# Gate and up weights streamed as four plain blocks a step, their sums formed on chip by GpSimd and VectorE

## The diff under test

The blocks of the gate and up weights are cast from int32 to bf16 by DRAM-to-DRAM transfers during the attention stage (`wgb_d`, `wub_d`, one a slot), and nothing is summed there. Each gate-and-up step loads four plain blocks (512 KB a matrix) into the ring, and the five sums are formed in the ring buffer one step ahead: three on GpSimd (`weights_sums`), two on VectorE (`weights_4`, behind the multiplication `hidden(12, ...)`, and `weights_7`, behind `hidden(21, ...)`). TensorE waits for each sum. The down weights are cast by the transfer that brings them into SBUF, in the first six steps. The normalisations of the next super-chunk are spread otherwise over steps and tiles, the loads and transposes of the feed-forward input are placed otherwise (the first transposes one slot earlier), and GpSimd's sums for them (`pair_sums`) are split over three slots.

```diff
-WAT = {1: 0, 3: 1, 4: 2, 6: 3, 7: 4, 2: 5, 5: 6}
+
+WAT = {2: 0, 7: 1, 6: 2, 5: 3, 1: 4, 3: 5, 4: 6}
...
-    wc_d = nc.dram_tensor("wc_d", [2 * NST, 128, 3584], BF16, kind="Internal").ap()
-    wdb_d = nc.dram_tensor("wdb_d", [NHC, 128, 1024], BF16, kind="Internal").ap()
+    wgb_d = nc.dram_tensor("wgb_d", [NHC, 128, 1024], BF16, kind="Internal").ap()
+    wub_d = nc.dram_tensor("wub_d", [NHC, 128, 1024], BF16, kind="Internal").ap()
...
+    def weights_of(m, st):
+
+        r = ring_of(m, st)
+        return ([r[:, b * 512:(b + 1) * 512] for b in range(4)],
+                {p: r[:, WAT[p] * 512:(WAT[p] + 1) * 512] for p in (1, 3, 4, 6, 7)})
...
-        def weights_store(k):
-
-            sy.wait_ge(s_wcp, k + 1)
-            sy.wait_ge(s_wcd, k + 1)
-            sy.dma_start(wc_d[k][:, 0:2560], wco[:]).then_inc(d_wcs[k % 2], 16)
-            sy.dma_start(wc_d[k][:, 2560:3584].rearrange("p (b e) -> p b e", b=2),
-                         wci[k % 2][:].rearrange("p (b e) -> p b e", b=4)[:, 0::3, :]).then_inc(
-                d_wcs[k % 2], 16)
-
         def ring_load(m, st):
+
             if st >= 2:
                 sy.wait_ge(s_prod[m], 6 * (st - 1))
-            sy.dma_start(ring_of(m, st)[:], wc_d[2 * (st % NST) + m]).then_inc(
+            i = st % NST
+            sy.dma_start(ring_of(m, st)[:, 0:2048].rearrange("p (u e) -> p u e", u=2),
+                         (wgb_d, wub_d)[m][i:i + NST + 1:NST].rearrange("u p e -> p u e")).then_inc(
...
-            if n >= 10 and n % 2 == 0 and (n - 10) // 2 < 2 * NST:
-                weights_store((n - 10) // 2)
-            if 32 < n < 58 and n % 8 == 1:
-                j = (n - 33) // 8
+            if 34 < n < 60 and n % 8 == 3:
+                j = (n - 35) // 8
                 sy.wait_ge(s_xc, j + 1)
                 sy.dma_start(xc_d[j], xc[:]).then_inc(d_xcs[j], 16)
             if n == 57:
-                for k in range(2):
-                    sy.wait_ge(d_wcs[k], 32 * NST)
+                sy.wait_ge(d_cast, 32 * NHC)
                 sy.wait_ge(*filled("v", NCH, 0, 1))
             if 57 <= n < 61:
                 ring_load((n - 57) % 2, (n - 57) // 2)
-            if 58 <= n < 62:
-                j = n - 58
+                j = n - 57
...
-                if more and s in (6, 8, 10):
-                    ln_load(8 * (n + 1) + (s - 6) // 2)
                 if st + 2 < NSTEP:
                     ring_load(0, st + 2)
                     ring_load(1, st + 2)
+                if more and s in (0, 3, 6, 9):
+                    ln_load(8 * (n + 1) + s // 3)
             for k in range(8):
-                y_load(8 * n + k)
-                if more and k < 5:
-                    ln_load(8 * (n + 1) + k + 3)
-                if more and k % 2 == 0:
-                    j = k // 2
+                if more and k in (0, 1, 3, 5):
+                    j = (k + 1) // 2
                     sy.wait_ge(s_xc, 4 * (n + 1) + j + 1)
                     sy.wait_ge(s_prod[1], 6 * NST * (n + 1))
                     sy.dma_start_transpose(x2T_cols(j), xc[:]).then_inc(d_xt2[j], 16)
+                y_load(8 * n + k)
+                if more and k < 4:
+                    ln_load(8 * (n + 1) + k + 4)
...
+        casts = [(w[i + h * NST], wb[i + h * NST]) for i in range(NST)
+                 for w, wb in ((wgT_d, wgb_d), (wuT_d, wub_d)) for h in range(2)]
...
-        def weights_load(k):
-
-            if k >= 2:
-                po.wait_ge(d_wcs[k % 2], 32 * (k // 2))
-            for h in range(2):
-                po.dma_start(wci[k % 2][:, h * 1024:(h + 1) * 1024],
-                             (wgT_d, wuT_d)[k % 2][k // 2 + NST * h]).then_inc(d_wci[k % 2], 16)
-
-        def weights_sum(k):
-            b11, b21, b12, b22 = (wci[k % 2][:, b * 512:(b + 1) * 512] for b in range(4))
-            po.wait_ge(d_wci[k % 2], 32 * (k // 2 + 1))
-            if k:
-                po.wait_ge(d_wcs[(k - 1) % 2], 32 * ((k - 1) // 2 + 1))
-            po.tensor_tensor(wco[:, 0:512], b11, b22, ALU.add)
-            po.tensor_tensor(wco[:, 512:1024], b12, b22, ALU.subtract)
-            po.tensor_tensor(wco[:, 2048:2560], b21, b22, ALU.add).then_inc(s_wcp, 1)
-            po.wait_ge(s_wcp, k + 1)
-
-        def pair_sums(l):
+        def weights_sums(st):
+
+            for m in range(2):
+                (b11, b21, b12, b22), at_p = weights_of(m, st)
+                po.wait_ge(d_ring[(2 * st + m) % 4], 16 * ((2 * st + m) // 4 + 1))
+                po.tensor_tensor(at_p[3], b12, b22, ALU.subtract).then_inc(s_w3[m], 1)
+                po.tensor_tensor(at_p[1], b11, b22, ALU.add).then_inc(s_w1[m], 1)
+                po.wait_ge(s_w3[m], st + 1)
+                po.tensor_tensor(at_p[6], b11, b12, ALU.add).then_inc(s_w6[m], 1)
...
-            if n >= 7 and n % 2 == 1 and (n - 7) // 2 < 2 * NST:
-                weights_load((n - 7) // 2)
-            if n >= 9 and n % 2 == 1 and (n - 9) // 2 < 2 * NST:
-                weights_sum((n - 9) // 2)
-            if 32 <= n < 57 and n % 8 == 0:
-                pair_sums((n - 32) // 4 + 1)
-            if n >= 8 and n % 2 == 0 and (n - 8) // 2 < NHC:
-                k = (n - 8) // 2
-                po.dma_start(wdb_d[k], wdT_d[k]).then_inc(d_cast, 16)
-        po.wait_ge(d_cast, 16 * NHC)
+            if 32 <= n < 59 and n % 8 < 3:
+                pair_sums((n - 32) // 8 * 2 + 1, n % 8)
+            if 8 <= n < 8 + 2 * NHC:
+                po.dma_start(casts[n - 8][1], casts[n - 8][0]).then_inc(d_cast, 16)
+        weights_sums(0)
...
-                if n == 0:
-                    po.dma_start(wd_sb[:, s * 2048:(s + 1) * 2048].rearrange("p (u e) -> p u e", u=2),
-                                 wdb_d[2 * s:2 * s + 2].rearrange("u p e -> p u e")).then_inc(
-                        d_wd[s], 16)
-                if more and s in (8, 10):
-                    l = 8 * (n + 1) + (s - 8) // 2
-                    root_a(l)
-                    x1_store(l)
-                    root_x(l)
+                if NST * n + s + 1 < NSTEP:
+                    weights_sums(NST * n + s + 1)
+                if n == 0 and s < 6:
+                    for k in (2 * s, 2 * s + 1):
+                        po.dma_start(wd_sb[:, k * 2048:(k + 1) * 2048].rearrange(
+                            "p (u e) -> p u e", u=2),
+                            wdT_d[2 * k:2 * k + 2].rearrange("u p e -> p u e")).then_inc(d_wd[k], 16)
+                if more and s >= 2:
+                    l = 8 * (n + 1) + (s - 2) // 3
+                    if s % 3 == 2 and s < 11:
+                        root_a(l)
+                    if s % 3 == 0:
+                        x1_store(l)
+                    if s % 3 == 1:
+                        root_x(l)
...
-        def weights_sum(k):
-            b11, b21, b12, _ = (wci[k % 2][:, b * 512:(b + 1) * 512] for b in range(4))
-            dv.wait_ge(d_wci[k % 2], 32 * (k // 2 + 1))
-            if k:
-                dv.wait_ge(d_wcs[(k - 1) % 2], 32 * ((k - 1) // 2 + 1))
-            dv.tensor_tensor(wco[:, 1024:1536], b21, b11, ALU.subtract)
-            dv.tensor_tensor(wco[:, 1536:2048], b11, b12, ALU.add).then_inc(s_wcd, 1)
+        def weights_4(st):
+
+            for m in range(2):
+                (b11, b21, _, _), at_p = weights_of(m, st)
+                dv.wait_ge(d_ring[(2 * st + m) % 4], 16 * ((2 * st + m) // 4 + 1))
+                dv.tensor_tensor(at_p[4], b21, b11, ALU.subtract).then_inc(s_w4[m], 1)
+
+        def weights_7(st):
+            for m in range(2):
+                (_, b21, _, b22), at_p = weights_of(m, st)
+                dv.wait_ge(s_w4[m], st + 1)
+                dv.tensor_tensor(at_p[7], b21, b22, ALU.add).then_inc(s_w7[m], 1)
...
                 diff(0, st)
                 seed22(0, st)
                 hidden(12, c12, 3, st)
+                if st + 1 < NSTEP:
+                    weights_4(st + 1)
                 diff(1, st)
                 seed22(1, st)
                 hidden(21, c21, 2, st)
-                if more and s in (8, 10):
+                if st + 1 < NSTEP:
+                    weights_7(st + 1)
+                if more and s in (3, 6, 9):
                     ln_b(l)
                 if st == 2:
                     dv.wait_ge(s_g, len(SLOTS))
@@ -1098,22 +1108,22 @@
                 hidden(11, c11, 7, st)
                 hidden(22, c22, 6, st)
...
+            te.wait_ge(s_w4[0], st + 1)
             product(0, 4, st, c21[0], True)
             product(0, 5, st, c12[0], True)
             if st == 0:
@@ -1360,23 +1371,32 @@
             else:
                 te.wait_ge(s_hid[21], st)
             te.wait_ge(d_ring[(2 * st + 1) % 4], 16 * ((2 * st + 1) // 4 + 1))
+            te.wait_ge(s_w4[1], st + 1)
             product(1, 4, st, c21[1], True)
             product(1, 5, st, c12[1], True)
             te.wait_ge(s_t5[0], st + 1)
+            te.wait_ge(s_w3[0], st + 1)
             product(0, 3, st, c12[0], False)
             te.wait_ge(s_seed11[0], st + 1)
```

(81 more changed lines are left out.)

## The computation

```python
# x: 8 x 4096 x 1024, f32; one sequence for each core
x = x + layernorm(block_sparse_attention(layernorm(x), Wq, bq, Wk, bk, Wv, bv))   # 16 heads of 64
z = layernorm(x)
gate = z @ (w_gate * SCALE).T        # w_gate, w_up: int32, 3072 x 1024; SCALE = 1/127
up   = z @ (w_up   * SCALE).T
h    = silu(gate) * up
x = x + layernorm(h @ (w_down * SCALE).T)                                         # w_down: int32, 1024 x 3072
```

## Baseline

| | before |
|---|---|
| time, median of 3 (lowest to highest) | 1538.63 us (1535.33 to 1540.96) |
| the profiled execution's own time | 1554.8 us |
| its span, slowest core (all cores) | 1553.8 us (1524.2 to 1553.8) |
| mean granted TensorE clock, slowest core | 0.961 |
| busy: TensorE, VectorE, ScalarE, GpSimd | 93%, 58%, 41%, 23% |
| DMA, mean | 188 GB/s, 292.31 MB in all |
| TensorE in gate-and-up products (L1326) | 590.5 us busy |
| TensorE in down products (L1401) | 320.3 us busy |

### One profiled run, no edit

How to read it: one execution, slowest core, us unless ns; L and a number is a source line. 1 busy time by engine, 2 the same in 40 slices (tenths; PEclk the granted TensorE clock), 3 DMA queues, 4 the chain that set the end, 5 groups by cost and what they waited for, 6 DMA issues and landing times.

```text
span 1553.8 us, 28129 instructions; the slowest of 8 cores (1524.2 to 1553.8 us)
## 1 busy us (share of the span) xinstructions
PE 1443.5 (93%) x9062; PEld 691.3 (44%) x9212; DVE 906.0 (58%) x1663; ACT 639.8 (41%) x858; POOL 353.7 (23%) x638
## 2 busy tenths in 40 slices
PE   5999998888889984999999999999999998999998
PEld 4444454444444442444444444444444443444444
DVE  5264444667676442557786556786556776555423
ACT  5365555555656482333322333322333322433211
POOL 2022444456566452000121000121000121000011
PEclk9888889999999997999999999999999999999999
DMA  8734979899998868756786456886445886444222
GB/s 250 238 83 89 193 162 194 199 233 227 231 225 192 205 164 193 237 190 218 252 256 179 149 171 193 238 253 196 155 170 186 243 244 208 156 143 142 75 94 96
DMA packets 181871, 292.31 MB, mean 188 GB/s; under 512 B 91744, under 2 KB 129632, under 8 KB 181344
## 3 DMA queue, kind: packets, MB, share of 16 engines
q1 hardware_dynamic: 162960, 232.29, 52.0%
q0 software_dynamic: 18480, 58.21, 15.3%
q10 hardware_dynamic: 288, 0.01, 0.0%
HBM read 212.34 MB, written 82.31 MB: 190 GB/s over the span
## 4 chain that ended last, share of the span: by engine, by line
PE 60%; DMA 11%; DVE 10%; issue 6%; POOL 5%; SPq 4%; ACT 2%; DVEq 0%; POOLq 0%; ACTq 0%
PE ps L1326 38%; DMA wc_d<-wci 7%; PE ps L1219 5%; PE ps L1401 5%; PE ps L1199 4%; PE ps L1188 3%; PE ps L1237 2%; DVE small L833 2%; SPq L478 2%; DVE small L834 2%; DMA xx<-x_in 1%; DMA x2T<-xc 1%; PE ps L1175 1%; POOL small L529 1%; DVE xn L841 1%
## 5 line engine op out<-in xcount | busy, mean ns | idle before, releaser
L1326 PE MATMUL ps<-x2T,ring 128*128 128x512 bf16 x2632 | 590.5, 381 | 34.0 <-DMA x2T<-xc_d 17.6
L1326 PEld LDWEIGHTS ps<-x2T,ring 128*128 128x128 bf16 x2688 | 260.0, 98 | 363.9 <-issue 64.0
L745 ACT ACTIVATE pb<-ps 128x1024 bf16<-128x1024 f32 (+1 forms) x256 | 244.6, 1007 | 216.9 <-PE ps L1237 216.4
L1401 PE MATMUL ps<-wd_sb,hs 128*128 128x512 bf16 x1459 | 320.3, 379 | 1.5
L529 POOL TENSOR_TENSOR small<-small 128x1 f32<-128x1 f32 x128 | 77.1, 603 | 737.4 <-DVE small L838 730.0
L1401 PEld LDWEIGHTS ps<-wd_sb,hs 128*128 128x128 bf16 x1488 | 145.6, 98 | 175.6
L1051 DVE TENSOR_TENSOR hs<-ps,sg 128x512 bf16<-128x512 f32 x192 | 130.9, 685 | 35.3 <-PE ps L1326 35.3
L797 ACT ACTIVATE sg<-ps 128x512 bf16<-128x512 f32 x192 | 114.4, 596 | 79.9 <-PE ps L1326 79.9
L801 ACT ACTIVATE ps<-ps,small 128x1024 f32<-128x1024 f32 x31 | 36.5, 1177 | 255.7 <-DVE small L962 255.7
L1199 PE MATMUL ps<-xT,wq_sb 128*128 128x512 bf16 x506 | 128.2, 396 | 1.0 <-issue 1.0
L546 POOL MEMSET pb<- 64x256 bf16 (+1 forms) x264 | 83.6, 317 | 159.3 <-ACT pb L745 131.6
(11 more groups left out here) (110 smaller groups left out, 1551.7 us busy)
## 6 DMA issues: line engine op xcount, KB each, us to landing
ring<-wc_d SPq DMA_DIRECT2D x96, 896.0 KB, 6.4
attn<-attn_d SPq DMA_DIRECT2D x32, 512.0 KB, 7.8
xx<-x_in SPq DMA_DIRECT2D x32, 512.0 KB, 9.0
x_d<-xx POOLq DMA_DIRECT2D x32, 512.0 KB, 7.5
x1r<-x_d SPq DMA_DIRECT2D x32, 512.0 KB, 4.2
out<-x1r POOLq DMA_DIRECT2D x31, 512.0 KB, 4.1
wc_d<-wco SPq DMA_DIRECT2D x24, 640.0 KB, 7.1
xst<-x_in SPq DMA_DIRECT2D x29, 512.0 KB, 5.3
```

Of the source, the lines that this page charges most:

```text
L745: ac.activation(p_unit(c, u, i)[:, :, lo:hi], sp.rearrange("p (h e) -> p h e", h=2)[:, :, lo:hi], AF.Exp).then_inc(s_exp, 1)
L1326: mm = te.matmul(out, ring_of(m, st)[:, o:o + 128], x2T[:, ((p - 1) * 4 + dc) * 512:((p - 1) * 4 + dc + 1) * 512], start=(start and dc == ...
L1401: mm = te.matmul(ys[:, h * 512:(h + 1) * 512], hs[hc][:, i % 8 * 128:(i % 8 + 1) * 128], wd_sb[:, hc * DM + h * 512:hc * DM + (h + 1) * 51 ...
```

## Measured

Slower: a run takes 5.6% more time than it did.

The changed kernel took 1626.71 us (median of 4; 1625.67 to 1629.45), the kernel before, on the same chip, 1539.8 us: a ratio of 1.0562, 95% interval [1.0517, 1.0607]. It is slower by about 87 us. In some executions of any of these kernels the cores of one die show a lower granted clock and take some per cent longer; all ratios here are of executions without that.

The account below looks back on a forecast made before the run. TensorE was taken to bound the gate-and-up steps and mostly the attention stage. From 1538.6 us, 30 us of gains came off and 61 us of step losses were added: about 1570 us, range 1525 to 1612.

Parts of the forecast that it names:

- forecast gain of 25: Attention stage: TensorE gets back 15 us of waiting for GpSimd's zeroed probabilities and 10 us for the first transposes.
- an estimated 5 us at the super-chunk edges, where less normalisation is left: Edges between super-chunks: less normalisation remains there, so the kernel gains an estimated 5 us.
- The collision of the sums: Gate-and-up steps: VectorE's and GpSimd's sums delay TensorE, 1.3 us a step, 47 times, 61 us.
- 0.3 us a step for VectorE's own sums: Gate-and-up steps: VectorE's two sums of 0.42 us overfill the 0.44 us wait before `diff`, costing about 0.3 us.
- the one meeting in the old trace: The one place where both engines summed at once: VectorE's sum took 1.37 us instead of 0.42, ending with GpSimd's.
- 15 of the 19.6 us of waits for GpSimd's zeros: Attention stage: TensorE waits 19.6 us for zeroed probabilities queued behind weight sums and their transfers; 15 us given back.
- 10 of the 17.6 us for the first transposes: Attention stage: the first transposes start a slot earlier beside smaller loads, giving back 10 of 17.6 us.

## Afterwards

### Why the prediction was right on the side and wrong on the size

The forecast was slower, at 1570 us with a range up to 1612; measured were 1626.7 us. The main cause of the measured outcome is SyncE's order at the edge between super-chunks: with the loads put back ahead of the transposes, and nothing else, the kernel took 1544.9 us, 1.0036 times the kernel before in place of 1.0562. Second comes the hold-up of VectorE by GpSimd's sums: with those replaced by memsets it took 1578.9 us. With both it ran at 0.975 times the kernel before. An attention stage shorter by 54 us, twice the forecast gain of 25, hides as much of the loss. With the loads put back the time lies 25 us below the forecast, about what this gain was underestimated by (29 us).

- **The step that failed: "an estimated 5 us at the super-chunk edges, where less normalisation is left".** The edge was booked as a gain because the diff leaves fewer normalisations there (five in place of six). The diff also moves each transpose ahead of the loads of its turn, and that was not followed through. Measured: the three down-projection stretches that a further super-chunk follows went from 259.7 to 304.2 us, and the first steps behind them from 40.5 to 86.7 us. Before, the next load was under way while VectorE formed the sums that the transpose needs; after, it was issued behind a transpose that holds the queue for 4.3 us and waits for those sums, and VectorE stood about 8 us a turn, 75 us over the three edges. With the loads put back ahead, the three stretches take 248.7 us, 11 less than before, and TensorE's wait for the transposes there (10.6 us before) is gone. So there was a gain at the edge to be had; whether it comes of the fewer normalisations or of the other tiles at which the transposes now stand was not taken apart.
- **The collision of the sums: mechanism right, price of the usual step too high, worst case missed.** Forecast were 0.3 us a step for VectorE's own sums and about 1 us more, on average, for waits on GpSimd: 61 us. In the 44 steps that are not the first of a super-chunk, the whole loss was 0.9 us a step (580.0 against 540.0), of which 0.4 us went when GpSimd's sums did (561.3 us) and 0.5 us stayed. The forecast read off the one meeting in the old trace that a VectorE sum waits for one GpSimd sum, 1.37 us in place of 0.42. In the first steps, where GpSimd is late and has its sums in a row, it waited for six of them: 6.98 us. With the loads put back, all steps together took 662.2 us, 65 more than before. That this is close to 61 is luck: about 40 us of it are in the 44 usual steps and 24 in the three first ones.
- **The first steps lose twice.** The three first steps behind the edges fell from 86.7 to 64.8 us with the order alone put back, to 62.8 with GpSimd's sums alone taken away, and to 39.5 with both: in the changed kernel VectorE waits 5.51 us at the end of the first edge for a residual load, GpSimd's turn comes after VectorE's last tiles, and its sums then fall in a row just where VectorE's stand.
- **TensorE's clock, not in the sum.** TensorE's pauses at the edges are followed by stretches at the lower of its two granted rates (1.2 in place of 2.4 GHz): behind the wait of 7.22 us at the first edge the granted clock was 0.50 from 800.4 to 804.0 us, and 9 products took 3.58 us (0.40 each) where 336 had taken 72.68 us (0.22 each) ahead of it. The windows of the changed kernel around that edge are the down projection, the first step behind it and the eleven steps after that. Each line gives the window, its length, the busy time and instructions of TensorE, its weight loads, VectorE, ScalarE and GpSimd, then the granted clock, the DMA share and GB/s:

```profile
720.30:820.80 100.50, 85.72 (x386) 38.09 (x385) 55.95 (x112) 21.30 (x21) 15.49 (x26) 0.94 0.57 169
820.80:849.00 28.20, 16.75 (x53) 6.18 (x54) 21.05 (x25) 6.64 (x10) 13.24 (x14) 0.74 0.33 125
849.00:996.20 147.20, 137.66 (x619) 59.91 (x618) 109.00 (x188) 52.33 (x90) 76.43 (x72) 0.99 0.38 115
```

  In the first step, behind waits of over 7 us, the mean granted clock is 0.74; in the eleven steps after it, with waits of about a microsecond each, 0.99. With the loads put back and GpSimd's sums left out the same first step was granted 1.00 and took 13.2 us, 12.46 of them busy. So of the 15 us that it lost, an estimated 4 are the slower products (16.75 us busy) and 11 are waits.
- **The attention gain was undersized.** 15 of the 19.6 us of waits for GpSimd's zeros and 10 of the 17.6 us for the first transposes were counted; the stage got 54 us shorter, and 69 us longer again when the old loads, sums and stores were added. No other wait was counted. VectorE's two sums and their waits for the stores left too: TensorE waited 8.1 us for VectorE's queries before, 1.3 after, and 28.0 when the old work was added. TensorE was also faster at the same products: up to the first gate-and-up product it was busy 503 us before, 492 after and 512 with the old work added (medians of the cores). The granted clock from 120 us to near the stage's end was 0.97 on four of the cores before (0.94 to 0.98 on the others), 0.98 to 0.99 after and 0.94 to 0.96 with the old work, so an estimated 11 of the 54 us are clock. The rest of the gain was not taken apart.

### What to carry to other kernels

Follow every transfer that a diff moves on a queue to what waits behind it: an issue that waits for a computation should not stand ahead of the loads that feed the next computation, even where the order looks like a detail. Before work is divided between GpSimd and VectorE, ask whether both read SBUF at once in front of something TensorE waits for, and price the meeting by all the GpSimd instructions that can come in a row there, not by one. A change with several parts can carry a good one: here the stage that lost its sums gained 54 us. With the order mended alone the kernel was level with the one before (1.0036); with GpSimd's sums left out of the computation as well it ran at 0.975 of it, which is no usable kernel but shows what those sums cost where they stand.

### What the runs showed of the hardware that was not expected

A VectorE sum with two SBUF inputs (0.42 us alone) does not merely wait for the GpSimd sum in progress: it stayed behind six in a row (6.98 us) and nine in a row (10.29 us), though in other steps it got in after one. The Trainium skill's page "SBUF — State Buffer", section "SBUF: two separate sides", says that of a VectorE operation with two SBUF inputs and a GpSimd operation that reads SBUF the one that starts first has the shared ports for the whole instruction, and the other blocks; a wait over several instructions is more than that sentence tells, and what decides between one and many no run here shows. A 128x512 sum in bf16 took 1.15 us on GpSimd and 0.42 on VectorE. A DMA transpose held SyncE's queue for 4.3 us at the edge shown of the changed kernel and 5.19 us at that of the kernel with the order put back; most plain loads held it for 0.3 to 0.5 us.
